# A sigmoid attention with one more pipeline step, an earlier V store, and routing and gathers that are issued earlier

**Profile.** One profiled execution on the slowest core, in us unless ns is written; L12 is line 12 of the kernel. 1 busy time (PEld: TensorE's weight loads), 2 busy tenths in 40 slices (PEclk: granted clock), 3 DMA queues, 4 the chain that ended last, 5 costly groups with the idle time before them and its releaser, 6 DMA issues.

```text
span 1307.5 us, 31315 instructions
## 1 busy us (share of the span) xinstructions
PE 1135.0 (87%) x10904; PEld 948.1 (73%) x10904; DVE 567.1 (43%) x1808; ACT 471.7 (36%) x1322; POOL 244.2 (19%) x297
## 2 busy tenths in 40 slices
PE   3899677899999999999994788789983799999966
PEld 3687455455899999999993566557652699999943
DVE  3586544454222222222223577457876132232233
ACT  3565544111222222222221345457661243444411
POOL 2111322072000000000002444123447000000044
PEclk9999756899999999999996799999995799999977
DMA  5522222124444115532243566211223545234233
GB/s 171 153 65 63 75 53 57 38 99 136 138 154 162 48 48 202 184 100 69 80 154 137 161 197 197 54 33 43 51 66 126 177 126 163 71 118 147 89 93 116
DMA packets 112799, 144.20 MB, mean 110 GB/s; under 512 B 49712, under 2 KB 98480, under 8 KB 107824
## 3 DMA queue, kind: packets, MB, share of 16 engines
q1 hardware_dynamic: 101744, 119.17, 30.0%
q0 software_dynamic: 6912, 18.88, 4.4%
q10 hardware_dynamic: 4032, 4.75, 1.1%
HBM read 109.19 MB, written 33.56 MB: 109 GB/s over the span
## 4 chain that ended last, share of the span: by engine, by line
PE 68%; DMA 12%; DVE 7%; issue 5%; POOL 3%; SPq 3%; ACT 2%; DVEq 0%; POOLq 0%
PE ps L1721 13%; PE pq L1721 7%; PE pk L1721 7%; PE po L1730 6%; PE pp L1730 6%; DMA GY<-expert_rows,packed 6%; PE pq L1446 4%; DMA W<-in_W 3%; PE po L1582 3%; PE ps L1476 2%; PE py L1446 2%; PE px L1432 2%; PE pp L1513 2%; PE px L1446 2%; POOL GY L587 2%
## 5 line engine op out<-in xcount | busy, mean ns | idle before, releaser
L1353 DVE SCALAR_TENSOR_TENSOR HB<-ps,W,GS 128x128 f32<-128x128 f32 x424 | 129.3, 347 | 291.3 <-PE ps L1721 291.3
L1721 PE MATMUL ps<-XT,W 128*128 128x128 f32 x1696 | 224.9, 276 | 0.0
L1721 PEld LDWEIGHTS ps<-XT,W 128*128 128x128 f32 x1696 | 207.3, 193 | 0.0
L587 POOL DMA_INDIRECT GY<-expert_rows,packed x64 | 61.6, 962 | 654.5 <-DMA expert_rows<-YS 633.1
L631 ACT COPY XT<-px 128x256 f32<-128x256 f32 x148 | 55.0, 372 | 278.8 <-PE px L1432 276.2
L1721 PE MATMUL pq<-XT,W 128*128 128x128 f32 x848 | 113.5, 277 | 4.0 <-DMA W<-in_W 4.0
L1721 PE MATMUL pk<-XT,W 128*128 128x128 f32 x848 | 112.8, 276 | 1.3 <-DMA W<-in_W 1.3
L1721 PEld LDWEIGHTS pq<-XT,W 128*128 128x128 f32 x848 | 104.0, 193 | 5.6 <-issue 3.9
L846 ACT ACTIVATE GS<-pk,W 128x128 f32<-128x128 f32 x212 | 66.2, 363 | 112.6 <-PE pk L1721 112.6
L1721 PEld LDWEIGHTS pk<-XT,W 128*128 128x128 f32 x848 | 104.0, 193 | 1.6 <-DMA W<-in_W 1.6
L846 ACT ACTIVATE GS<-pq,W 128x128 f32<-128x128 f32 x212 | 66.2, 363 | 93.2 <-PE pq L1721 93.2
(11 more groups left out here) (217 smaller groups left out, 1782.6 us busy)
## 6 DMA issues: line engine op xcount, KB each, us to landing
W<-in_W SPq DMA_DIRECT2D x12, 1542.0 KB, 7.0
CXT<-in_ctxT SPq DMA_DIRECT2D x16, 1028.0 KB
XS<-sorted_rows SPq DMA_DIRECT2D x84, 128.0 KB, 2.0
b<-in_b SPq DMA_DIRECT2D x84, 128.0 KB, 3.0
expert_rows<-YS SPq DMA_DIRECT2D x84, 128.0 KB, 2.7
W<-in_W SPq DMA_DIRECT2D x9, 1028.0 KB, 5.6
W<-in_W SPq DMA_DIRECT2D x12, 768.0 KB, 6.0
v_rows<-VS SPq DMA_DIRECT2D x48, 136.0 KB
```

Source lines behind the costliest of these rows:

```text
L587: nc.gpsimd.indirect_dma_start(out=GY[:, t % 2, c, :], out_offset=None, in_=expert_rows[m], in_offset=bass.IndirectOffsetOnAxis(ap=packed[ ...
L1353: last = nc.vector.scalar_tensor_tensor(out=HB[:, u, 2 * r + i, :], in0=bank[3 + par][:, i * P:(i + 1) * P], scalar=bias, in1=GS[:, par, i ...
L1721: last = mm(bank[bk][:, i * P:(i + 1) * P], W1[:, u, col:col + P], XT[:, u, c, :], start=(c == 0), stop=(c == 1))
```

**Starting point.**

| stretch, us | what runs in it | TensorE busy, us | mean granted clock | VectorE busy, us |
|---|---|---|---|---|
| 16 to 100 | k = 0 | 84.00 | 0.96 | 53.83 |
| 100 to 148 | k = 0, start of k = 1 | 39.72 | 0.84 | 28.03 |
| 148 to 240 | k = 1 | 69.66 | 0.65 | 43.37 |
| 240 to 332 | shared expert, routing of layer 0 | 86.58 | 0.99 | 42.09 |
| 332 to 692 | experts of layer 0 | 358.68 | 1.00 | 98.77 |
| 692 to 815 | k = 2 | 88.21 | 0.82 | 72.84 |
| 860 to 960 | k = 3 | 98.03 | 1.00 | 79.40 |
| 960 to 1022 | end of k = 3, routing, scatters | 27.37 | 0.68 | 37.34 |
| 1022 to 1251 | experts of layer 1 | 224.43 | 0.99 | 65.78 |
| 1251 to 1307 | last sum and projection | 34.26 | 0.69 | 20.34 |

**Task.**

```python
# sigmoid self attention of layer 0 (x is layer-normed)
Q, K, V = x_h * sign(bv_q), x_h * sign(bv_k), x_h * sign(bv_v)
scores = einsum('bqhd,bkhd->bhqk', Q, K) * SCALE
attn = where(causal, sigmoid(scores * 4.0), 0.0)
out = einsum('bhqk,bkhd->bqhd', attn, V)
# mixture of layer 0 (x is layer-normed)
ys = geglu(xf @ Ws1 + bs1) @ Ws2 + bs2
top_val, top_idx = top_k((xf @ Wr + br) / TAU, 2)
...
return ys + yr
# the six blocks, one after the other
x = x + _L0_xattn_ref(_layernorm(x, axis=-1), ...)
x = x + _L0_attn_ref(_layernorm(x, axis=-1), ...)
x = x + _L0_ffn_ref(_layernorm(x, axis=-1), ...)
x = x + _L1_xattn_ref(_layernorm(x, axis=-1), ...)
x = x + _L1_attn_ref(_layernorm(x, axis=-1), ...)
x = x + _L1_ffn_ref(_layernorm(x, axis=-1), ...)
```

**Modification.** In k = 1 TensorE scores first in the step, transposes the previous probabilities, and weighs V one tile later (st-3), into bank 6 or 7 in turn; ScalarE takes the sigmoid first; the residual sum and the router follow on tiles st-4 to st-8, with the router's tiles and logits in separate banks, and the pair runs two steps more. V is stored for tile st and loaded for tile st-1. In k = 2 the gathers move to the head of GpSimd's step. In k = 3 each router group is decided one step sooner, and 12 of 16 tiles are scattered inside the steps (8 before). The zero rows behind the sorted rows are written by the sync engine ahead of the first experts, not by ScalarE's queue in k = 0.

```diff
-            for st in range(3, NT + 3 if k == 2 else NT + 2):
+            for st in range(3, NT + 3 if k == 2 else NT + 4):
...
+                if k == 1:
+                    store_v(ta)
+                    load_v(ta - 1)
+                elif live(ta):
...
+            def store_v(t):
+                if live(t):
+                    wait(sp, "v_sb", 1, t + 1)
+                    wait_dma(sp, "vb", 1, t - 2)
+                    sp.dma_start(v_rows[t % 2], VS[:, t % 2, :, :, :].rearrange("p h g e -> p (h g e)")).then_inc(s["vd"][t % 2], 16)
+            def load_v(t):
+                if live(t):
+                    wait_dma(sp, "vd", 1, t)
+                    wait(sp, "o_ps", 1, t - 1)
+                    for h in range(4):
+                        sp.dma_start(VB[32 * h:32 * h + 32, t % 2, :, h, :], ...).then_inc(s["vb"][t % 2], 16)
...
             def experts(m):
                 if m == 0:
+                    zero_spare_rows()
                     weight_loads()
...
+                if k == 2 and live(tf + 1):
+                    gather_results(0, tf + 1)
...
                     root("var", "rstd", s, n_before("var", k), tf, tf % 2)
...
-                if k == 2 and live(tf + 1):
-                    gather_results(0, tf + 1)
...
-                if k == 0 and st == 5:
-                    zero_spare_rows()
...
+                        wait(dve, "o_ps", 1, td + 1)
+                        nc.vector.tensor_tensor(X[:, td, :], X[:, td, :], bank[6 + td % 2][:, 0:D], ALU.add).then_inc(s["res"], 1)
...
+                def weigh_k1():
+                    if live(to):
+                        u = to % 2
+                        wait(pe, "pt_sb", 1, to + 1)
+                        wait_dma(pe, "vb", 1, to)
+                        wait(pe, "res", 1, max(to - 1, 0))
...
-                    for g in group_at(6, st):
+                    for g in group_at(5, st):
...
-                    order = (transpose_x, route_lg, transpose_probs, score, weigh_v, route_t)
+                    order = (score, transpose_x, transpose_probs, weigh_k1, route_t, route_lg)
...
-                    for st in range(NT + 3, NT + 7):
+                    for st in range(NT + 3, NT + 6):
```

More of the change, by code:

```diff
@@ L239, in build @@
         ROUTE_T = (bank[1][:, 0:2 * P], bank[5][:, 0:2 * P])
-        ROUTE_LG = (bank[1][:, 256:256 + E0], bank[5][:, 256:256 + E1])
-        ROUTE_RANK = (bank[0][:, 256:352], bank[5][:, 288:320])
-        ROUTE_CNT = (bank[0][:, 352:352 + E0], bank[5][:, 320:320 + E1])
+        ROUTE_LG = (bank[2][:, 0:E0], bank[5][:, 256:256 + E1])
+        ROUTE_RANK = (bank[1][:, 256:352], bank[5][:, 288:320])
+        ROUTE_CNT = (bank[1][:, 352:352 + E0], bank[5][:, 320:320 + E1])
+        SHARED_A = (bank[0], bank[3])
         s = {n: [new_sem(f"s_{n}{i}") for i in range(2)] if n in PER else new_sem("s_" + n) for n in USES}
@@ L331, in group_ranked @@
         def group_ranked(st):
-            return len([g for g, (t0, t1) in enumerate(GROUPS[1]) if t1 + 6 < st])
+            return len([g for g, (t0, t1) in enumerate(GROUPS[1]) if t1 + 5 < st])
         def group_at(lag, st):
@@ L393, in attention_step @@
                     sp.dma_start(CXT[:, tf % 2, :, :, :], a["ctxT"][:, one(tf), :, :, :]).then_inc(s["cxt"][tf % 2], 16)
-                if live(ta):
+                if k == 1:
+                    store_v(ta)
+                    load_v(ta - 1)
+                elif live(ta):
                     u = ta % 2
@@ L411, in attention_step, with zero_spare_rows @@
                                          v_rows[u].rearrange("(b k) (h e) -> h k b e", b=BT, h=4)[h]).then_inc(s["vb"][u], 16)
+            def store_v(t):
[8 more added lines that the diff above has]
+                    for h in range(4):
+                        sp.dma_start(VB[32 * h:32 * h + 32, t % 2, :, h, :],
+                                     v_rows[t % 2].rearrange("(b k) (h e) -> h k b e", b=BT, h=4)[h]).then_inc(s["vb"][t % 2], 16)
+            def zero_spare_rows():
+                for m, e in enumerate((E0, E1)):
+                    rows = sorted_rows[m][CAP * e * P:(CAP + 1) * e * P, :].rearrange("(p j) d -> p j d", p=P)
+                    sp.dma_start(rows, zeros[:].unsqueeze(1).to_broadcast([P, e, D])).then_inc(s_zero_rows, 16)
             def expert(m, t):
@@ L521, in attention_step @@
                 tm = st + 1
+                if k == 2 and live(tf + 1):
+                    gather_results(0, tf + 1)
+                if k == 3:
+                    for t in SCATTER_EARLY.get(st, ()):
+                        scatter_tile(1, t)
                 if k == 2 and live(tm):
@@ L540, in attention_step @@
                     route_root(1, to)
+                    for t in SCATTER_LATE.get(st, ()):
+                        scatter_tile(1, t)
                 if k == 0 and st == 0:
@@ L552, in attention_step @@
                     nc.gpsimd.tensor_tensor(QR[:], RT[:, 0, :], RT[:, 1, :], ALU.add).then_inc(s["rot"], 1)
-                if k == 2 and live(tf + 1):
-                    gather_results(0, tf + 1)
                 if k == 1:
-                    route_root(0, st - 3)
-                if k == 3:
-                    scatter_due(st)
+                    route_root(0, st - 4)
+            SCATTER_EARLY = {11: (1,), 12: (3,), 15: (5,), 16: (7,), 18: (8, 9)}
+            SCATTER_LATE = {10: (0,), 11: (2,), 14: (4,), 15: (6,), 18: (10, 11)}
             def route_root(m, t):
@@ L575, in scatter_tile @@
                         in_=XNA[:, t, :], in_offset=None).then_inc(q["scat"], 16)
-            def scatter_due(st):
-                if 0 <= st - 11 < 8:
-                    scatter_tile(1, st - 11)
             def gather_results(m, t):
@@ L592, in moe @@
                 q = ms[m]
-                if m == 0:
-                    route_root(0, NT - 1)
-                for t in range(0 if m == 0 else 8, NT):
+                for t in range(0 if m == 0 else 12, NT):
                     scatter_tile(m, t)
@@ L622, in mlp_loads @@
                     act.dma_start(dst, src).then_inc(s_load[3 if n == "Ws1" else 2], 16)
[L624 to L628, removed]
             def move(out_, in_):
@@ L760, in attention_step @@
                 elif k == 1:
[L761 to L765, removed]
                     if live(tb):
@@ L770, in attention_step @@
                                              scale=4.0 * HD ** -0.5).then_inc(s["prob"], 1)
+                    move_xt()
+                    move_probs_t()
+                    if live(ta):
+                        wait(act, "xt_sb", 1, ta + 1)
+                        spread(KB[:, ta % 2, :, 0, :], QK[:, ta % 2, 0, :], sign_mask[:, 0, :], range(HG)).then_inc(s["kb"], 1)
+                    move_route_t(0, st - 6)
                 elif k == 2:
@@ L863, in moe @@
                 if m == 0:
-                    move_route_t(0, NT - 3)
                     act.preload_act_table(ACT.Gelu)
@@ L991, in step_k1 @@
                 def step_k1():
-                    tr, tn = st - 3, st - 4
-                    base = n_before("stat", 1)
+                    td, tn = st - 4, st - 5
+                    take_logits(0, st - 8)
                     if live(tf):
@@ L996, in step_k1 @@
                         nc.vector.bn_stats(stats[:, tf % 2, :], X[:, tf, :]).then_inc(s["stat"], 1)
-                    if live(ta):
+                    if live(td):
                         if live(tf):
                             wait(dve, "stat", 1, tf + 1)
-                        if live(tr):
-                            wait(dve, "res", 1, tr + 1)
-                        spread_k1()
+                        wait(dve, "o_ps", 1, td + 1)
+                        nc.vector.tensor_tensor(X[:, td, :], X[:, td, :], bank[6 + td % 2][:, 0:D], ALU.add).then_inc(s["res"], 1)
@@ L1003, in step_k1 @@
                     elif live(tf):
-                        hold_until(s["stat"], base + tf + 1)
-                    elif live(tr):
-                        hold_until(s["res"], n_before("res", 1) + tr + 1)
+                        hold_until(s["stat"], n_before("stat", 1) + tf + 1)
                     if live(tf):
                         nc.vector.bn_aggr(mv[:, tf % 2, :], stats[:, tf % 2, :]).then_inc(s["mv"], 1)
+                    spread_k1()
+                    if live(tf):
                         wait(dve, "mv", 1, tf + 1)
+                        if live(td):
+                            wait(dve, "res", 1, td + 1)
@@ L1010, in step_k1 @@
                         nc.vector.tensor_scalar(var[:, tf % 2, :], mv[:, tf % 2, 1:2], EPS, None, ALU.add).then_inc(s["var"], 1)
+                    elif live(td):
+                        hold_until(s["res"], n_before("res", 1) + td + 1)
+                    if live(td):
+                        route_stats(0, td)
                     route_norm(0, tn)
-                    if live(tr):
-                        route_stats(0, tr)
                     if live(tf):
```

(71 more changed lines are left out.)

**Outcome.** The edit saved 1.2% of the run time.

The changed kernel takes 1293.37 us (median of four runs, 1290.7 to 1293.79) against 1309.82 us, a ratio of 0.9875 (95% interval 0.9839 to 0.9912): 16.5 us faster, where 40 us were forecast. It lies inside the stated range, 1250 to 1296, near its slow end, and within 2% of the time before, for which the chance was put at 0.23. The profiled execution took 1293.79 us with a span of 1291.8 us.

A forecast was written before the change was run, and what follows sets the result against it. The prediction took two changed stages to be held by a loop through several engines, not one engine. Savings of 14 + 17 + 5 + 4 = 40 us take 1310 us to about 1271 us, between 1250 and 1296.

The forecast's parts named there:

- the last attention is bound by TensorE at full clock, so its earlier scatters give nothing there: Rotary attention of layer 1: TensorE sets the pace at full clock, so scattering tiles earlier gains nothing there.
- 4 us won behind it: Before the second experts, TensorE idles 19.57 us; one routing round less ahead of the table gives about 4 us.
- Early gathers, forecast 17 us: Cross attention of layer 1: gathers issued a step ahead remove VectorE's wait for rows; 16 steps give about 17 us.
- VectorE's chain alone, 6.35 us: Cross attention of layer 1: with early gathers only VectorE's own chain, about 6.35 us, is left; mean step was 7.4.
- Sigmoid attention, forecast 14 us: Sigmoid attention: deeper pipeline takes 4.8 us a step where the mean was near 6, two steps more; about 14 us saved.
- the sync engine's queue, estimated at 4.3 us a step: Sigmoid attention: four loads, their landing and one store on the sync engine's queue remain per step, estimated at 4.3 us.
- Zero rows, forecast 5 us: First attention: zero rows no longer run beside its loads, one of which held the chain 5.96 us; about 5 us saved.

**Why the prediction was wrong: the last attention gave back half.**

The changed kernel gained 16.5 us and not 40. The main cause is in the rotary attention of layer 1, whose scatters and router groups were brought forward. With both put back, and all else of the change kept, the kernel took 1274.68 us, 18.7 us less than the changed kernel's 1293.37. That would have been a gain of 36 us, close to the forecast, but partly by luck: the sigmoid attention gained about 9 us more than forecast, and the gathers about 9 us less. The gain that stayed comes mostly from the sigmoid attention: the changed kernel with the rotary attention, the gathers and the zero rows put back took 1287.29 us against 1310.44 us before, 23.2 us.

**The step that failed: "the last attention is bound by TensorE at full clock, so its earlier scatters give nothing there", and 4 us won behind it.** TensorE was the limit there at 7.2 us a step in the kernel before, but its operands had little slack. In the run with scatters and router groups put back, GpSimd's sum of the rotated halves is ready 0.4 to 0.9 us before TensorE transposes it. The two scatters of a tile, put ahead of that sum, take 2.33 us of GpSimd's queue; TensorE then waits up to 1.9 us for the sum. From tile 8 to tile 15 the attention takes 65.0 us, and 53.2 before. With the scatters alone put back it takes 57.2 us, and the kernel 1280.57 us: the scatters are 12.8 us of the loss. Not all of it is idle time: in the changed kernel the granted clock falls to 0.97 in these steps and to 0.55 behind them (1.00 and 0.70 before). The Trainium skill (GPSIMD Engine Reference, section 4, When to use GPSIMD) advises VectorE for elementwise work with two inputs, as about twice as fast. The trace agrees on the ratio: this sum takes 1.27 us on GpSimd and a product of the same 128x512 on VectorE 0.69 us. No run here moved the sum.

The other 5.9 us are the router groups: the first choice of a group of tiles (each token's first expert), eight operations from 916.28 to 918.88, stands on VectorE ahead of the attention's output, and the second choice follows in the same step. TensorE waits 1.7 us for the output in such steps; with the groups put back that wait is 0.4 us in all. The forecast that one routing round less gives 4 us in the tail failed too: from tile 15 to the expert table it took 42.2 us, 37.6 before. The last roots of the router's norm stood behind scatters on GpSimd; with the scatters alone put back, and the round still saved, the tail took 39.3 us, and 37.5 with the groups put back as well. So the saved round showed no gain.

**Early gathers, forecast 17 us: a new wait took their place.** The mean step was put at 7.4 us (the gathered sums before give 7.80) and the new one at VectorE's chain alone, 6.35 us. The sync engine's queue was left out: context load, V store behind it, landing, V loads. In the changed kernel the V loads go 4.84 us after the store was issued, and one whole turn, from context load to context load, is 7.17 us. So the gathers help almost only in the first five tiles; the last ten steps take 7.57 us before and 7.90 after. Put back on top of the rotary attention, the late gathers cost 7.6 us. With the context tiles loaded from ScalarE's queue in place of the sync engine's, TensorE's wait ahead of the context scores went, the last ten steps took 7.41 us, and the kernel 1286.1 us: the turn of that queue had held these steps. The Trainium skill (Trainium Kernel Development and Optimization, Key Constraints) says that issuing transfers from several engines saves only the sequencer's issue time. The trace agrees: the ordinary steps lose 0.54 us each, about the load's issue on the sync engine's queue (0.43 us, 0.54 to the next issue), and not the 4.84 us behind it; with the load on the other queue the V loads still go 5.10 us after the store (740.12 to 745.22).

**Sigmoid attention, forecast 14 us: right in kind, too small.** By its own terms, 16 steps of 6 us against 18 of 4.8, the forecast would have been about 10 us and not 14 (and the whole 36, not 40). The residual sums are 4.41 us apart where 4.8 was taken (6.06 before); the same sum with these is 17.6 us. The clock still moves the step: two steps at 1.00 take 7.40 us (188.36 to 195.76), two at 0.67 take 10.54 (168.90 to 179.44). The changed kernel's residual sums left the chain of waits, and the shared expert starts 22.9 us earlier, of which the zero rows are 5. One part of the reasoning was wrong: the sync engine's queue, estimated at 4.3 us a step, doesn't hold the step. With V loaded in the same step as it is stored the kernel took 1291.74 us, so the store one tile ahead has no measurable share.

**Zero rows, forecast 5 us: right.** Writing them in the first attention again cost 5.0 us; there they bring back a step of 13.3 us among steps of 6.1 (55.59 to 68.92), with a context load of 6.10 us on the chain, while the stores of zeros are under way.

The four differences, 23.2 for the sigmoid attention and what else stayed changed, 5.0 for the zero rows, 7.6 for the gathers, less 18.7 for the rotary attention, come to 17.1 us. They must come near the 16.5 measured, as each is the step from one kernel to the next; so the sum doesn't confirm the single terms.

**What to carry to other kernels.**

Work that is moved into idle time of an engine goes into that engine's order, and whatever stands behind it comes later. Before moving, read how long ahead of its use the next result on that queue is ready (here 0.4 to 0.9 us), and compare it with the length of what is put in front (2.33 us). With the scatters behind the sum, TensorE's wait for it was gone. When a wait is removed, list every loop that passes through the step, the issuing queues of the transfers too, and take the longest of what remains.

**What was not expected.**

A small V store issued right behind a 1028 KB load lets its dependents go only 4.84 us later (733.84 to 738.68), where about 1.9 us passed in the sigmoid attention (165.33 to 167.23), which has no such load. The shared queue isn't the reason: with the load on ScalarE's queue, issued 0.78 us ahead of the store, it was 5.10 us (740.12 to 745.22). In the kernel before, where the same store came 4.77 us behind the load (728.11 and 732.88), the V loads went 2.41 us after it (735.29). So the wait goes with a large load that is still under way, on either queue; by what mechanism is not shown.

And the granted clock in the sigmoid attention rose from 0.66 to 0.79, while TensorE was busy 52.84 of 66.23 us, 65.00 of 87.34 before.
